# First stage of a token tower: moments folded by plain arithmetic, ranks from two one-hots, marks and tags moved between engines

**Profiler page.** The page is one execution under the profiler, slowest core; times in us unless marked ns, Lnnn a source line. Parts: engine busy times, 40 slices in busy tenths (PEclk is TensorE's granted clock), DMA queues, the critical chain, the costliest instruction groups (busy, mean ns, idle before and its releaser), DMA issues.

```text
span 1627.0 us, 26378 instructions
## 1 busy us (share of the span) xinstructions
PE 1358.3 (83%) x7947; PEld 725.9 (45%) x7947; DVE 1316.7 (81%) x3618; ACT 1200.7 (74%) x2694; POOL 1075.0 (66%) x951
## 2 busy tenths in 40 slices
PE   2567776767669993279999999999999999999996
PEld 1445555655436662134444444444444444444441
DVE  4599999999846774278888888988888898989882
ACT  2699999998535552237878788887878788887875
POOL 6888898884367774865766767676766767673111
PEclk9899999898779997579999999999999999999998
DMA  2122222222257772547475665647465665647330
GB/s 54 35 63 59 72 64 63 74 59 55 57 139 195 198 196 77 73 67 88 73 93 75 88 82 82 88 73 100 73 91 76 88 82 82 89 74 87 52 45 20
DMA packets 175139, 134.30 MB, mean 83 GB/s; under 512 B 52277, under 2 KB 167190, under 8 KB 174998
## 3 DMA queue, kind: packets, MB, share of 16 engines
q1 hardware_dynamic: 140182, 98.93, 36.6%
q0 software_dynamic: 34816, 33.68, 10.6%
HBM read 49.16 MB, written 33.22 MB: 51 GB/s over the span
## 4 chain that ended last, share of the span: by engine, by line
PE 43%; DVE 7%; POOL 4%; issue 3%; DMA 1%; SPq 1%; ACT 1%; POOLq 0%; ACTq 0%
PE s_ps L1396 13%; PE o_ps L1414 12%; PE max_ps L1383 11%; DVE top L1547 4%; PE misc L1372 3%; POOL y_pairs L1218 3%; PE misc L1364 2%; DMA q_st<-top_rows 1%; DVE o L1590 1%; SPq L1294 1%; PE misc L1351 1%; PE misc L1358 1%; DVE c_stats L1569 1%; PE misc L1343 1%; DVE c_mom L1576 1%
## 5 line engine op out<-in xcount | busy, mean ns | idle before, releaser
L1547 DVE TENSOR_REDUCE top<-max_ps 125x2 f32<-125x1000 f32 x512 | 602.3, 1191 | 94.4 <-PE max_ps L1383 88.2
L1462 ACT ACTIVATE p<-s_ps 125x500 f32<-125x500 f32 x1024 | 551.0, 591 | 151.2 <-PE s_ps L1396 143.1
L1396 PE MATMUL s_ps<-q_st,k_st 98*125 98x500 bf16 x1024 | 401.8, 393 | 9.1 <-DMA q_st<-top_rows 5.3
L1383 PE MATMUL max_ps<-k_st,q_st 96*125 96x500 bf16 x1024 | 389.6, 384 | 20.3 <-DMA k_st<-k_parts 11.7
L1218 POOL DMA_INDIRECT y_pairs<-y_slots,slots x256 | 312.9, 1222 | 70.4 <-issue 68.0
L1396 PEld LDWEIGHTS s_ps<-q_st,k_st 98*125 98x125 bf16 x1024 | 138.0, 135 | 296.1 <-ACT p L1462 201.8
L1414 PE MATMUL o_ps<-p,v 125*17 125x500 f32 x2048 | 264.0, 588 | 0.3
L1383 PEld LDWEIGHTS max_ps<-k_st,q_st 96*125 96x125 bf16 x1024 | 141.5, 139 | 85.4 <-issue 30.9
L1227 POOL TENSOR_TENSOR c_rstd<-c_var,minus_half 125x4 f32<-125x4 f32 x64 | 66.1, 1032 | 168.1 <-DVE c_var L1580 167.3
L275 POOL DMA_INDIRECT g<-in_L_tok_emb_table,ids_t x116 | 151.7, 1307 | 32.9 <-issue 31.4
L936 POOL DMA_INDIRECT xs<-x_rows,who x128 | 120.9, 945 | 42.6 <-issue 34.6
(11 more groups left out here) (193 smaller groups left out, 2739.0 us busy)
## 6 DMA issues: line engine op xcount, KB each, us to landing
q_st<-q_parts SPq DMA_DIRECT2D x192, 125.0 KB, 5.1
k_st<-k_parts SPq DMA_DIRECT2D x192, 125.0 KB, 7.7
x_rows<-x SPq DMA_DIRECT2D x32, 257.8 KB
y_slots<-y SPq DMA_DIRECT2D x32, 256.0 KB
x_t<-x_t SPq DMA_DIRECT2D x32, 250.0 KB, 5.5
xt<-x_t SPq DMA_DIRECT2D x32, 250.0 KB
out_h<-res SPq DMA_DIRECT2D x32, 250.0 KB
w<-in_L_ffn_w SPq DMA_DIRECT2D x96, 64.0 KB
```

Of the source, the lines that this page charges most:

```text
L1383: last = pe.matmul(max_ps[:T, t % 2, k, :L], q_st[:NROW, s.q4, head, c * T:(c + 1) * T], k_st[:NROW, s.q4 ^ 1, head, :], start=True, stop= ...
L1396: pe.matmul(s_ps[:T, k, :L], k_st[:, s.q4 ^ 1, head, c * T:(c + 1) * T], q_st[:, s.q4, head, :], start=True, stop=True).then_inc(products, 1)
L1462: act.activation(p[:, t // 4 % 2, t % 4, k, :], s_ps[:T, k, :L], ACT.Exp, scale=float(D) ** -0.5).then_inc(exps, 1)
L1547: dve.tensor_reduce(top[:, t // 8, t // 2 % 4, t % 2 * 2:t % 2 * 2 + 2], max_ps[:T, t % 2, :, :L], axis=AX.X, op=ALU.max, negate=True).the ...
```

**Timings so far.**

| | us |
|---|---|
| median of 3 runs | 1631.05 |
| lowest, highest | 1630.84, 1631.77 |
| profiled execution, its own time | 1628.7 |
| its span in the profile | 1627.0 |
| busy: TensorE, VectorE, ScalarE, GpSimd | 1358.3, 1316.7, 1200.7, 1075.0 |
| window 180 to 240 us: TensorE, VectorE, ScalarE, GpSimd | 44.15, 58.48, 56.68, 53.58 |

**Reference program.**

```python
def _layernorm(x, axis=-1, eps=1e-05):
    m = jnp.mean(x, axis=axis, keepdims=True)
    v = jnp.var(x, axis=axis, keepdims=True)
    return (x - m) / jnp.sqrt(v + eps)

# token stage
g = layer_norm(emb_table[gene], gamma_g, beta_g)
v = layer_norm(w_val[None] * value[..., None] + b_val[None], gamma_v, beta_v)
h = g + v
# h = h + scan(layernorm(h)); then on x = layernorm(h) the experts:
gates = jax.nn.sigmoid(x @ Wg.T + bg)
cands = jnp.tanh(x @ Wc.T + bc)          # scan of (1 - gates, gates * cands)
...
scores = jax.nn.sigmoid(xf @ gate_w.T)
top_scores, top_idx = jax.lax.top_k(scores, 2)
flat_e = top_idx.reshape(-1)
oh = jax.nn.one_hot(flat_e, E, dtype=jnp.int32)
pos = jnp.take_along_axis(jnp.cumsum(oh, axis=0), flat_e[:, None], axis=1)[:, 0] - 1
buf = jnp.zeros((E, CAP, d)).at[flat_e, pos].set(x_pairs, mode='drop')   # CAP = 256
...
h = h + experts(x)
h = h + attention(layernorm(h)); h = h + ffn(layernorm(h))
```

**Patch.** Four things change in the first stage. The moments and the spread no longer come from an aggregation for each chunk and norm (12 in an iteration) and an addition of epsilon: five elementwise operations on all chunks and norms combine the two half statistics that each statistics operation leaves (mean and squared deviations of even and odd elements). The mask (sum of the two one-hots) isn't formed; TensorE counts ranks with twice as many products, one for each one-hot. VectorE makes 7 of the 8 marks instead of 5, ScalarE one instead of three. The row tag moves from GpSimd to ScalarE.

```diff
-MARKS = 5
+MARKS = 7
...
-            def tag_pairs(s):
+            def tag_tiles(s):
                 pool.wait_ge(masked, s.b + 1)
                 if s.after(2):
                     pool.wait_ge(placed, s.b - 1)
-                pool.tensor_tensor(tagged[:, s.q2, :, :, 0, :], hot[:, s.q2, :, :, :],
-                                   row_no[:, :].unsqueeze(2).unsqueeze(3).to_broadcast([T, C, 2, E]), ALU.mult).then_inc(row_tagged, 1)
                 number = tile_no[:, s.tile():s.tile() + C].unsqueeze(2).unsqueeze(3).to_broadcast([T, C, 2, E])
                 pool.tensor_tensor(tagged[:, s.q2, :, :, 1, :], hot[:, s.q2, :, :, :], number, ALU.mult).then_inc(tile_tagged, 1)
...
+            def tag_row(s):
+                act.wait_ge(masked, s.b + 1)
+                if s.after(2):
+                    act.wait_ge(placed, s.b - 1)
+                act.activation(tagged[:, s.q2, :, :, 0, :], hot[:, s.q2, :, :, :], ACT.Copy,
+                               scale=row_no[:, 0:1]).then_inc(row_tagged, 1)
...
                 if s := it(4):
                     copy_xt(s)
+                if s := it(8):
+                    tag_row(s)
                 if s := it(6):
                     copy_x3t(s)
...
-            def of_chunk(s, k, times):
-                return bc(mask[:, s.q2, k, :], 1, times, [T, times, E])
+            def of_chunk(s, k, j, times):
+                return bc(hot[:, s.q2, k, j, :], 1, times, [T, times, E])

             def rank(s):

                 pe.wait_ge(masked, s.b + 1)
                 for k in range(C - 1):
-                    add_pairs(ones, k + 1, C, of_chunk(s, k, C - 1 - k))
-                add_pairs(before, 0, C, mask[:, s.q2, :, :]).then_inc(rank_ready, 1)
+                    for j in range(2):
+                        add_pairs(ones, k + 1, C, of_chunk(s, k, j, C - 1 - k))
+                for j in range(2):
+                    last = add_pairs(before, 0, C, hot[:, s.q2, :, j, :])
+                last.then_inc(rank_ready, 1)

             def count_rest(s):

                 pe.wait_ge(rank_read, s.b + 1)
                 for k in range(1, C):
-                    add_pairs(ones, 0, k, of_chunk(s, k, k))
-                add_pairs(not_before, 0, C, mask[:, s.q2, :, :])
+                    for j in range(2):
+                        add_pairs(ones, 0, k, of_chunk(s, k, j, k))
+                for j in range(2):
+                    add_pairs(not_before, 0, C, hot[:, s.q2, :, j, :])
...
-            def fold_stats(norm, now, taken):
+            def fold_halves(now, norms, taken):
+
                 dve.wait_ge(dve_done, taken)
-                for c in range(C):
-                    n.done(dve.bn_aggr(moments[:, now.q2, norm, c, :], stats[:, norm, c, :]))
+                mean_a, spread_a = stats[:, norms, :, 1], stats[:, norms, :, 2]
+                mean_b, spread_b = stats[:, norms, :, 4], stats[:, norms, :, 5]
+                parted = n.done(dve.tensor_tensor(apart[:, norms, :], mean_a, mean_b, ALU.subtract))
+                n.done(dve.tensor_tensor(means[:, now.q2, norms, :], mean_a, mean_b, ALU.add))
+                n.done(dve.scalar_tensor_tensor(out=within[:, norms, :], in0=spread_a, scalar=D * EPS, in1=spread_b,
+                                                op0=ALU.add, op1=ALU.add))
+                dve.wait_ge(dve_done, parted)
+                squared = n.done(dve.scalar_tensor_tensor(out=between[:, norms, :], in0=apart[:, norms, :], scalar=0.25,
+                                                          in1=apart[:, norms, :], op0=ALU.mult, op1=ALU.mult))
+                dve.wait_ge(dve_done, squared)
+                dve.scalar_tensor_tensor(out=spread[:, norms, :], in0=within[:, norms, :], scalar=1.0 / D,
+                                         in1=between[:, norms, :], op0=ALU.mult, op1=ALU.add).then_inc(spread_ready, 1)
...
-                lit = n.done(dve.tensor_tensor(
+                dve.tensor_tensor(
                     hot[:, s.q2, :, :, :], expert_no[:, :].unsqueeze(1).unsqueeze(2).to_broadcast([T, C, 2, E]),
-                    bc(x3[:, s.q4, :, D + 2:], 3, E, [T, C, 2, E]), ALU.is_equal))
-                dve.wait_ge(dve_done, lit)
-                dve.tensor_tensor(mask[:, s.q2, :, :], hot[:, s.q2, :, 0, :], hot[:, s.q2, :, 1, :],
-                                  ALU.add).then_inc(masked, 1)
+                    bc(x3[:, s.q4, :, D + 2:], 3, E, [T, C, 2, E]), ALU.is_equal).then_inc(masked, 1)
...
                 if summed:
                     dve.wait_ge(h_summed, summed.b + 1)
-                    h_taken = take_stats(h_rows(summed), 1)
-                if folding:
-                    fold_stats(0, now, g_taken[-1])
-                if summed:
-                    fold_stats(1, now, h_taken)
+                    take_stats(h_rows(summed), 1)
                 if scanned_b:
                     add_scan(scanned_b)
                     dve.wait_ge(scan_added, scanned_b.b + 1)
-                    fold_stats(2, now, take_stats(h_rows(scanned_b), 2))
+                    take_stats(h_rows(scanned_b), 2)
                 if norms:
-                    dve.wait_ge(dve_done, n.now())
-                    dve.tensor_scalar(spread[:, norms, :], moments[:, now.q2, norms, :, 1], EPS, None, ALU.add).then_inc(spread_ready, 1)
+                    fold_halves(now, norms, n.now())
...
                 if norms:
                     dve.wait_ge(rstd_ready, now.b)
-                    dve.scalar_tensor_tensor(out=shift[:, now.q2, norms, :], in0=moments[:, now.q2, norms, :, 0], scalar=-1.0,
+                    dve.scalar_tensor_tensor(out=shift[:, now.q2, norms, :], in0=means[:, now.q2, norms, :], scalar=-0.5,
                                              in1=rstd[:, now.q2, norms, :], op0=ALU.mult, op1=ALU.mult).then_inc(shift_ready, 1)
```

More of the change, by code:

```diff
@@ L166, in front @@
         stats = sb("stats", [T, 3, C, 6])
-        moments = sb("moments", [T, 2, 3, C, 2])
+        means = sb("means", [T, 2, 3, C])
+        apart = sb("apart", [T, 3, C])
+        within = sb("within", [T, 3, C])
+        between = sb("between", [T, 3, C])
         spread = sb("spread", [T, 3, C])
@@ L188, in front @@
         hot = sb("hot", [T, 2, C, 2, E], BF16)
-        mask = sb("mask", [T, 2, C, E], BF16)
         rank_e = sb("rank_e", [T, C, 2, E])
@@ L306, in body @@
                 if s := it(8):
-                    tag_pairs(s)
+                    tag_tiles(s)
                 if norms := norms_of(it):
@@ L620, in body @@
             def body(it):
-                now, rows, folding, summing, summed, flowing, scanned_b, routed = it.now, it(0), it(1), it(2), it(3), it(4), it(5), it(7)
+                now, rows, summing, summed, flowing, scanned_b, routed = it.now, it(0), it(2), it(3), it(4), it(5), it(7)
                 norms = norms_of(it)
@@ L641, in body @@
                     dve.wait_ge(gathered[rows.q4], rows.b4 * 64 + 64)
-                    g_taken.append(take_stats(lambda c: g[:, rows.q4, c, :], 0))
+                    take_stats(lambda c: g[:, rows.q4, c, :], 0)
                 if summing:
@@ L656, in body @@
                     mark_slots(routed)
-            g_taken = [take_stats(lambda c: g[:, 0, c, :], 0)]
+            take_stats(lambda c: g[:, 0, c, :], 0)
             pipeline(dve, LAST, body, first=1)
```

**Predicted.** VectorE, busy 58.5 us of 60, bounds the first stage; 1.01 + 0.59 + 0.29 - 0.55 - 0.42 = 0.9 us a block, after waits 0.75, over 32 blocks 24 us: predicted 1607 us, between 1599 and 1619.

**Outcome.** Run time went down by 0.9%.

| | before | after |
|---|---|---|
| median, us | 1631.41 | 1617.61 |
| lowest, highest | 1630.84, 1633.82 | 1613.95, 1618.18 |
| ratio, 95% interval | | 0.991, 0.9894 to 0.9926 |
| first lookup of the second stage (xs), us from the start | 455.2 | 441.7 |
| mean distance of fifteen successive rank readings ("a block") | 12.09 | 11.51 |

The kernel is 0.9% faster. The page's span fell by 10.7 us (1627.0 to 1616.3), the medians by 13.8; the first stage alone ends 13.5 us sooner.

The account below looks back on a forecast made before the run.

Parts of the forecast that it names:

- VectorE as the bound: First stage, about 100 to 400 us: VectorE bounds the kernel, busy 58.5 us of 60, ScalarE 56.7, GpSimd 53.6, TensorE 44.
- ScalarE stays below VectorE: ScalarE loses gap passes (0.87) and about 0.5 at L371, gains a tag of about 0.65: 0.7 us less.
- The five small operations cost 0.55 us: VectorE's moment chain: five operations as small as the shift, one free and one dependent start 0.28 us together, give about 0.55.
- the tag's leaving GpSimd: GpSimd in the first stage: it loses one tag of 1.04 us.
- the danger that the forecast named: Small operations cost 0.5 us each, not 0.1; a block grows by 1.1 us, time about 1666 us; chance of slower 0.03.
- The spread was held by GpSimd's tag: Spread at L636 takes 0.59 us, the equally small shift 0.16; it ends with GpSimd's second tag, so likely stalls on it.
- the size of the sum: VectorE's net saving a block: 1.01 + 0.59 + 0.29 - 0.55 - 0.42 = 0.9 us.
- The terms of the aggregations, the spread and the mask: VectorE's savings a block: twelve aggregations 1.01 us of busy time, the spread 0.59, the mask 0.29.
- the marks: Two more marks on VectorE cost 2 x 0.21 = 0.42 us a block.
- The allowance and the number of blocks: Less small waits between engines, 0.75 us is saved in each of 32 routed blocks, 24 us.
- TensorE's eight products more are hidden: TensorE gains eight bf16 products, about 1 us, held by its 16 idle us in 60; flow and scan hide 1.9.

**Why the prediction was right on the direction and too high on the gain.**

The change made the kernel 13.8 us faster, from 1631.4 to 1617.6 us, inside the predicted range of 1599 to 1619, 1.4 us from its end, and some 10 us above the predicted 1607. The main cause is that VectorE, which sets the pace of the first stage, needs 0.58 us less for each block (12.09 to 11.51 us). Counted from the start of each instruction to the start of the next, twelve aggregations, the addition of epsilon (the spread) and the mask gave back 1.78 us a block, and five small operations and two more marks took 1.18. That held only because GpSimd made one tag fewer and was out of the way when the short chain of moments ran. In the profiled executions the first stage ends 13.5 us sooner, about as much as the medians fell.

**VectorE as the bound: right.** It is busy 58.59 us of 60 in the changed kernel (58.48 before). When two marks were given back to ScalarE, the changed kernel had ScalarE busy 59.73 us of 60, and took 1633.5 us: ScalarE stays below VectorE, as the forecast had it, but only with two of its three marks gone. By its busy share, ScalarE's work fell by about 0.6 us a block (forecast 0.7); its tag takes 0.72 us (forecast 0.65).

**The five small operations cost 0.55 us: right, but only by where the row tag went.** They take 0.56 us from start to start. The forecast counted the tag's leaving GpSimd as relief of an engine with room. It saw the hold of a tag on the old spread, but didn't ask what the new chain would meet. The subtraction at its head starts 0.98 us into the 1.04 us of the tag that is left and takes 0.18 us, as if alone, in every block from 120 to 340 us; the forecast didn't work this out, so that it came out is luck. The tag's move is the condition for the gain: with the row tag put back on GpSimd alone, the changed kernel took 1642.1 us (block 12.37 us), and the kernel before with the five operations alone took 1644.4 us (block 12.58 us), both slower than the 1631.4 us at which all began. The trace of the latter shows the subtraction at the head of the chain at 1.53 us for 12 elements a partition, ending with GpSimd's second tag. This is near the danger that the forecast named (small operations at 0.5 us each); the hold falls on the first one or two of them, and 0.9 to 1.3 us more in all is enough. The Trainium skill, page "SBUF — State Buffer", section "Who interferes with whom", has a rule that fits: a VectorE tensor_tensor with both inputs in SBUF contends with GpSimd's reads, and issue order decides which of two such operations blocks. The traces agree that a tag holds it, 1.53 us against 0.18 us where it isn't held; on the order they differ, since the subtraction waited for the second tag too, whose record starts 0.46 us after its own.

**The spread was held by GpSimd's tag: right.** With the aggregations and this spread put back in the changed kernel, where no tag runs beside it, the same instruction took 0.17 us in place of 0.59. That kernel took 1628.7 us with a block of 11.97 us, so the five operations are worth 0.46 us a block once the tag is away.

**The step that failed is the size of the sum, 0.92 us a block; measured were 0.58.** The terms of the aggregations, the spread and the mask were taken from busy time where the pace goes by the distance of starts. VectorE instructions overlap: the spread's record was 0.59 us, but the next instruction started after 0.49; the aggregations had 1.01 us of busy time and 0.96 of distance with the wait. The mask went the other way, 0.33 by distance (0.21, a wait of 0.03 and 0.08 of overlap at the operation before) against 0.29. The largest miss is the marks: two more were put at 0.42 us and cost 0.62, since they run into GpSimd's gather. The sum from distances is 0.96 + 0.49 + 0.33 - 0.56 - 0.62 = 0.60, beside the measured 0.58. With the fourth gather of each block taken off GpSimd (its rows copied from fixed places) a mark took 282 ns instead of 364, and the block 11.29 us; the time of that kernel stayed at 1618.8 us, as its later stages took 4.3 us longer, for a reason that isn't settled.

**The allowance and the number of blocks.** The forecast took 0.17 us off the sum for small waits and multiplied the 0.75 that was left by 32 blocks. Against 0.58 that is 5.4 us too much, about half of the miss. The other half is that 0.58 isn't won in all 32. Between the first and the 24th reading of ranks (one VectorE instruction a block) the distance fell from 277.8 to 264.4 us, 13.4 us or 0.58 for each of 23 blocks; the rest of the stage gave 2.5 us more, and the filling of the pipeline cost 2.4: the first reading of ranks is at 93.3 us instead of 90.9. The waits of VectorE from 70 to 100 us show where, first after, then before (who, for whom, us in total, times, longest):

```profile
DVE inflow L574 <- ACT cand L322: 4.2, 2, 3.0
```

```profile
DVE inflow L549 <- ACT cand L322: 1.9, 2, 1.4
```

VectorE waits 2.3 us longer for ScalarE's candidates. The cause isn't settled: the first reading of ranks is at 92.5 to 94.9 us in all six other kernels as well. Two of them leave TensorE's products as before, and they are the earliest (the mask put back, 92.5) and the latest (the five operations alone, 94.9), so that TensorE's additional products are not needed for it. TensorE's granted clock from 60 to 80 us goes with it: 0.83 before, 0.66 after, and 0.66 to 0.74 in the six others, all between its levels 1.2 and 2.4 GHz in the mean. No run isolates it.

**TensorE's eight products more are hidden: right.** With the mask and the products counted from it put back, the kernel took 1623.6 us; TensorE had 2.2 us less to do in 60 and nothing came of it. The mask is worth 0.29 us a block.

Taken out one at a time from the changed kernel, the parts are worth 0.86 (row tag on ScalarE), 0.48 (seven marks on VectorE), 0.46 (five operations for the aggregations and the spread) and 0.29 us (no mask) a block, far more than 0.58 together. They don't add up: the tag's move is what lets the five operations pay, and the two marks' move makes the room on ScalarE that the tag needs.

**What to carry to other kernels.**

Count a full engine by the distance of starts, not by busy time or records. When an instruction chain on VectorE is shortened or brought forward, look at what GpSimd runs at the new moment: one subtraction of 12 elements a partition met two tags there and turned a saving into a loss of 0.7%. Price a part of a change with the others in place, as here the tag's move was worth nothing in the forecast's sum and 0.86 us a block when it was undone.

**What the runs showed of the hardware.**

A mark (VectorE tensor_scalar, bf16, about 281 ns) is not held by the whole of a GpSimd gather, whose record is 1.21 us. Instruction by instruction, between 120 and 340 us of the traces: marks that start up to 0.46 us after the gather's start take 277 to 289 ns. In the five kernels that have marks later than that in a gather, and in each of their blocks, a mark that starts 0.59 to 0.66 us after it takes 601 to 648 ns, and the one behind it, at 0.78 to 0.86 us, takes 472 to 519. Marks that start 1.12 us after it or later take 277 to 290 ns. The held marks end 0.02 to 0.03 and 0.09 to 0.10 us after the gather's record. Less its own 281 ns, the first held mark would be let go about 0.95 us after the gather's start (0.60 + 0.63 - 0.28, an estimate). The kernel before never met this stretch: its last mark starts 0.46 us into the gather. The marks of the changed kernel, 180 to 300 us (count: least, median, greatest ns):

```profile
L636 DVE TENSOR_SCALAR at<-slot_no,pos x70: 280/282/643, 186.5 to 291.2; 125x256 bf16<-125x256 bf16 x70
```

and those of the kernel with the fourth gather taken off GpSimd:

```profile
L652 DVE TENSOR_SCALAR at<-slot_no,pos x77: 277/282/288, 185.9 to 300.0; 125x256 bf16<-125x256 bf16 x77
```

The Trainium skill, page "SBUF — State Buffer", section "SBUF: two separate sides", says that of a GpSimd operation and a VectorE operation that both need the port pair shared by the two engines, the one that starts first holds it for its whole instruction. For GpSimd's elementwise tags the traces agree in part. The held operations of 0.59 and 1.02 us start inside a tag and end within 0.05 us after it. But the one of 1.53 us also waited for a tag that started after it, and a subtraction that starts 0.98 us into a tag of 1.04 takes 0.18 us, as if alone. For the gather they differ at its start: the marks of its first 0.46 us aren't held. That the same port is what holds the marks is argued, not shown.
